# Edge layers of a graph network: dot product with the edge vector on features, vector messages as one outer product, new step orders, no filler matmuls

## The diff under test

The vector features of an edge are multiplied by its own edge vector (`along`: `fv_y = fv * ys`) before the weights, so that the dot product becomes part of one matmul and `msg_d` has one block of columns in place of three. Vector messages from scalars are one broadcast outer product (`outer`) over both tiles, and `combine` adds the products with the first edge component for all 161 columns at once. For that the two PSUM banks of a lane are one tensor. `along` runs on VectorE in the first layer and on GpSimd in the others. The matmuls with the lane's own rows (`self_s`, `self_v`) move from `add_up` to `messages`; a new ScalarE step `keep_into` takes over part of `keep_attr`, with its waits for the scatter and the store. SyncE loads `ys` as a fourth transfer of `load`. Each layer has an `order` and a `part` of its own, and the six filler matmuls of a lane are gone.

```diff
-    w["msg_d"] = sb(f"edge{l}_msg_d", [V, 3 * (1 + S)])
+    w["msg_d"] = sb(f"edge{l}_msg_d", [V, 1 + S])
...
+            ("ys", [V, LANES, W], F32),
+            ("fv_y", [V, LANES, W], F32),
+            ("attr_now", [P, LANES, J], F32),
...
-    part = 10.70
-    early = 4.0
-    order = [("load", 0.0), ("keep_attr", 0.0), ("keep_busy0", 1.41), ("turn_attr", 2.9),
...
-             ("scatter", 33.1), ("store_new", 33.1)]
-    order = [("load_dst", 0.0)] + [(step, begin + early) for step, begin in order]
-
-    fill = [(3, 1, 6)]
+    part = (8.60, 8.60, 8.30)[l]
+    order = [
...
+              ("merge", 39.42), ("widen", 39.47), ("scatter", 42.24), ("store_new", 45.17)],
+             [("load_dst", 2.09), ("load", 2.42), ("keep_attr", 3.21), ("roots", 5.58), ("root_attr", 7.35),
+              ("turn_attr", 7.48), ("mask", 7.7), ("normalize", 7.88), ("copy_attr", 9.07), ("turn_src", 10.21),
+              ("copy_src", 13.27), ("gather_next", 14.81), ("turn_dst", 16.02), ("hidden1", 16.21),
+              ("copy_dst", 16.39), ("linear", 17.51), ("activate1", 18.08), ("copy_linear", 19.4),
+              ("keep_into", 19.75), ("weights", 21.03), ("along", 21.87), ("products", 22.35), ("messages", 24.74),
+              ("outer", 25.17), ("add_self", 27.45), ("combine", 29.44), ("add_up", 30.14), ("copy_sums", 31.43),
+              ("limit_count", 32.77), ("invert", 33.59), ("part_attr", 33.73), ("half_factor", 35.16),
+              ("whole_factor", 36.65), ("add_messages", 38.16), ("measure", 40.19), ("merge", 40.74),
+              ("widen", 41.42), ("store_new", 44.84), ("scatter", 48.82)],
...
+              ("scatter", 55.15)]][l]
...
+    def along_y(eng, n, i):
+
+        eng.wait_ge(t["act"][n], count_at(t, i + 1, "act", "linear_copied"))
...
+        eng.tensor_tensor(e["fv_y"][:, n, :], e["fv"][:, n, :], e["ys"][:, n, :], ALU.mult
+                          ).then_inc(t[along][n], 1)
...
+                sp.dma_start(e["ys"][:, n, :], y_t[:, bass.ds(i * ROWS + W * n, W)].unsqueeze(0).broadcast_to([U, 3, W])
                              ).then_inc(attrs_loaded[n], 16)
...
-                one(v.tensor_tensor(e["p3"][:, n, :], b[0:V, W:2 * W], e["fv"][:, n, :], ALU.mult), n)
-
-            def combine(k):
...
+                one(v.tensor_tensor(e["p3"][:, n, :], b[0:V, W:2 * W], e["fv_y"][:, n, :], ALU.mult), n)
+
+            def outer(n, i):
+
+                v.wait_ge(t["pe"][n], count_at(t, i + 1, "pe", "messages"))
+                own = slice(J * n, J * n + J)
+                v.tensor_tensor(e["msg"][:, n, :, 1 + VS:1 + X].rearrange("p j (w c) -> p j w c", c=3),
+                                pairs[n][0:P, :, 0:U].unsqueeze(3).broadcast_to([P, J, U, 3]),
+                                e["y"][:, own, 1:4].unsqueeze(2).broadcast_to([P, J, U, 3]), ALU.mult)
+                one(v.tensor_copy(e["msg"][:, n, :, 0:1 + S], pairs[n][0:P, :, U + 1 + X:U + 2 + X + S]), n)
+
+            def combine(n, i):
+
+                after(i, n, "outer")
+                for j in range(J):
+                    ins = v.scalar_tensor_tensor(e["msg"][:, n, j, 0:1 + X], banks[2 * n + j][0:P, U:U + 1 + X],
+                                                 e["y"][:, J * n + j, 0:1], e["msg"][:, n, j, 0:1 + X],
+                                                 ALU.mult, ALU.add)
+                one(ins, n)
...
             def keep_attr(n, i):
...
-                act.wait_ge(scattered[n], 16 * J * i + 16)
-                gate(act, t)
...
+            def keep_into(n, i):
+
+                act.wait_ge(scattered[n], 16 * J * i + 16)
+                gate(act, t)
...
+                one(act.activation(e["new"][:, n, :, A:A + 1], e["attr_now"][:, n, :].unsqueeze(2), ACT.Copy), n)
...
-                    ins = pe.matmul(bank[0:P, 193:388], e["p3"][:, n, c], w["msg_d"][:, :], start=True, stop=True)
...
+                    pe.matmul(bank[0:P, U + 1 + X:U + 2 + X + S], e["p3"][:, n, c], w["msg_d"][:, :],
+                                    start=True, stop=True)
+                    pe.matmul(bank[0:P, OWN:OWN + VS], e["ds_t"][:, n, c], w[f"self_s{l}"][0:S + 1, :],
+                              start=True, stop=True)
...
+            def add_up(n, i):
+                wait("dve", n, i, "combined")
+                wait("dve", n, i, "self_added")
+                wait("act", (n - 1) % LANES, i if n else i - 1, "sums_copied")
+                one(run_sums(pe, e, banks, n, M), n)
```

More of the change, by code:

```diff
@@ L893, in edge_weights @@
         r_wav = raw("wa_v", [V, 1], wa[S:S + U, :].unsqueeze(1).broadcast_to([U, 3, 1]))
-    w["msg_a"] = sb(f"edge{l}_msg_a", [128, 1 + S + U])
+    w["msg_a"] = sb(f"edge{l}_msg_a", [128, U + 1 + VS])
     w["msg_c"] = sb(f"edge{l}_msg_c", [V, V])
-    w["msg_d"] = sb(f"edge{l}_msg_d", [V, 3 * (1 + S)])
+    w["msg_d"] = sb(f"edge{l}_msg_d", [V, 1 + S])
     with nc.Block() as block:
@@ L921, in _ @@
                                 last_factor, None, ALU.mult)
-            v.tensor_scalar(w["msg_a"][0:S, 1:1 + S], r_ss[0:S, :], fan, None, ALU.mult)
-            v.tensor_scalar(w["msg_a"][S:128, 1 + S:1 + S + U], r_vs[S:128, :], fan, None, ALU.mult)
+            v.tensor_scalar(w["msg_a"][S:128, 0:U], r_vs[S:128, :], fan, None, ALU.mult)
+            v.tensor_scalar(w["msg_a"][0:S, U + 1:U + 1 + S], r_ss[0:S, :], fan, None, ALU.mult)
+            v.tensor_scalar(w["msg_d"][:, 1:1 + S], r_sv[:, :], fan * 3 ** -0.5, None, ALU.mult)
             if wa is not None:
-                v.tensor_scalar(w["msg_a"][0:S, 0:1], r_wa[:, :], fan, None, ALU.mult)
+                v.tensor_scalar(w["msg_a"][0:S, U:U + 1], r_wa[:, :], fan, None, ALU.mult)
+                v.tensor_scalar(w["msg_d"][:, 0:1], r_wav[:, :], fan * 3 ** -0.5, None, ALU.mult)
             for c in range(3):
[L927 to L933, removed]
+                v.tensor_scalar(w["msg_c"][:, :].rearrange("p (w c) -> p c w", c=3)[:, c, :], r_vv[:, :],
+                                w["mod3"][:, c:c + 1], fan, ALU.mult, ALU.mult)
     return basis, hid
@@ L1098, in edges_layer @@
     ordered_view = [None if x is None else x.rearrange("(t p) f -> p t f", p=P) for x in ordered]
-    two = ["hidden2"] * (l == 0), ["activated2"] * (l == 0)
-    factors = [["half_factor"], ["count", "inverse", "part", "half_factor"], []][l]
-    t = lane_steps(sem, f"edges{l}",
[L1102 to L1108, removed]
@@ L1122, in edges_layer @@
-    order = [("load_dst", 0.0)] + [(step, begin + early) for step, begin in order]
-    fill = [(3, 1, 6)]
+    part = (8.60, 8.60, 8.30)[l]
+    order = [
+             [("load", 0.05), ("turn_attr", 3.8), ("copy_attr", 3.97), ("normalize", 5.62), ("keep_attr", 5.73),
+              ("gather_next", 8.01), ("load_dst", 8.42), ("mask", 9.36), ("turn_src", 9.91), ("hidden1", 12.06),
+              ("copy_src", 13.56), ("activate1", 13.58), ("turn_dst", 14.64), ("hidden2", 15.11),
+              ("activate2", 16.58), ("copy_dst", 17.59), ("linear", 18.48), ("copy_linear", 20.09),
+              ("weights", 21.05), ("along", 21.86), ("products", 22.25), ("keep_into", 24.44), ("messages", 26.65),
+              ("outer", 27.85), ("add_self", 28.63), ("combine", 28.65), ("add_up", 31.71), ("copy_sums", 33.34),
+              ("half_factor", 34.89), ("whole_factor", 36.18), ("add_messages", 37.09), ("measure", 38.85),
+              ("merge", 39.42), ("widen", 39.47), ("scatter", 42.24), ("store_new", 45.17)],
[8 more added lines that the diff above has]
+              ("widen", 41.42), ("store_new", 44.84), ("scatter", 48.82)],
+             [("load", 0.09), ("load_dst", 7.07), ("keep_attr", 9.04), ("roots", 13.37), ("root_attr", 15.2),
+              ("mask", 15.38), ("normalize", 17.03), ("turn_src", 17.12), ("turn_attr", 17.76), ("copy_src", 18.64),
+              ("copy_attr", 19.65), ("turn_dst", 19.74), ("copy_dst", 20.07), ("hidden1", 20.48), ("linear", 22.26),
+              ("activate1", 23.64), ("copy_linear", 24.84), ("along", 25.55), ("weights", 26.32),
+              ("gather_next", 27.72), ("keep_into", 28.07), ("products", 29.5), ("messages", 31.94), ("outer", 34.2),
+              ("add_self", 35.27), ("combine", 35.4), ("add_up", 37.33), ("copy_sums", 37.76),
+              ("whole_factor", 40.45), ("add_messages", 42.0), ("measure", 42.82), ("merge", 46.0), ("widen", 47.46),
+              ("scatter", 55.15)]][l]
@@ new lines, in edges_layer @@
+    done = {"pe": {"turn_attr": "attr_turned", "turn_src": "src_turned", "hidden1": "hidden1", "turn_dst": "dst_turned",
+                   "hidden2": "hidden2", "linear": "linear", "weights": "weights", "messages": "messages",
+                   "add_up": "summed"},
+            "act": {"keep_attr": "attr_kept", "copy_attr": "attr_copied", "copy_src": "src_copied",
+                    "activate1": "activated1", "copy_dst": "dst_copied", "activate2": "activated2",
+                    "copy_linear": "linear_copied", "keep_into": "into_kept",
```

(73 more changed lines are left out.)

33 lines of the change are left out of this document (22 added, 11 removed).

## The program it belongs to

```python
f_s, f_v = _fctp_scalar_attr(xs, xv, Wl1_0, Wl1_1, a)
h = jax.nn.gelu(edge_scalar_attr @ Wfc1 / np.sqrt(8.0))
h = jax.nn.gelu(h @ Wfc2 / np.sqrt(64.0))
w = h @ Wfc3 / np.sqrt(64.0)
w0, w1, w2, w3 = (w[:, :64], w[:, 64:128], w[:, 128:160], w[:, 160:192])
gs, gv = f_s[edge_src], f_v[edge_src]
y0, y1 = edge_attr[:, 0], edge_attr[:, 1:4]
mid0 = w0 * gs * y0[:, None]
mid1 = w3 * jnp.einsum('euc,ec->eu', gv, y1) * INV_SQRT3
mid2 = (w1 * gs)[:, :, None] * y1[:, None, :]
mid3 = w2[:, :, None] * gv * y0[:, None, None]
seg = lambda x: jax.ops.segment_sum(x, edge_dst, num_segments=N) * inv
mid_s = jnp.concatenate([seg(mid0), seg(mid1)], axis=1)
mid_v = jnp.concatenate([seg(mid2), seg(mid3)], axis=1)
out_s = mid_s @ Wl2_s * (a / np.sqrt(96.0))[:, None]
out_v = jnp.einsum('nuc,uw->nwc', mid_v, Wl2_v) * (a / np.sqrt(96.0))[:, None, None]
alpha = mid_s @ Wa * (a / np.sqrt(96.0))[:, None]
res_s, res_v = sc_s + alpha * out_s, sc_v + alpha[:, :, None] * out_v
# and then: x = _layernorm(x + res)
```

## Where the time went without the edit

| | before |
|---|---|
| median of 3 runs | 9245.86 us (9240.2 to 9255.14) |
| profiled execution, own time | 9231.65 us |
| its span | 9229.7 us |
| TensorE (PE) busy | 7975.6 us, 86% |
| VectorE (DVE) busy | 7893.8 us, 86% |
| ScalarE (ACT) busy | 4512.2 us, 49% |
| GpSimd (POOL) busy | 5351.4 us, 58% |
| mean granted TensorE clock | 0.943 |
| first store of new rows, layer 1 | at 3009.0 us |
| first load of ordered rows, layer 2 | at 4042.4 us |
| last copied sums, layer 3 | at 6358.0 us |

### One profiled run, no edit

One profiled execution on the slowest core, in us unless ns is written; L12 is line 12 of the kernel. 1 busy time (PEld: TensorE's weight loads), 2 busy tenths in 40 slices (PEclk: granted clock), 3 DMA queues, 4 the chain that ended last, 5 costly groups with the idle time before them and its releaser, 6 DMA issues. The chain is left out here.

```text
span 9229.7 us, 233025 instructions
## 1 busy us (share of the span) xinstructions
PE 7975.6 (86%) x55923; PEld 7281.8 (79%) x55923; DVE 7893.8 (86%) x39248; ACT 4512.2 (49%) x17307; POOL 5351.4 (58%) x6708
## 2 busy tenths in 40 slices
PE   7999999999998999978888688885788788783998
PEld 7999999999997888867666577774777777773998
DVE  7999999999997888868888688885888888887998
ACT  5888888888886333323322233331222222221554
POOL 4666666666666777755555455554444444441777
PEclk9999999999998999989999899997888888886999
DMA  3444444444443333322222222221111111111222
GB/s 96 141 139 141 139 141 138 140 139 141 137 141 106 76 77 77 77 61 68 68 68 68 58 58 57 57 57 37 39 39 39 40 40 39 39 40 39 82 82 68
DMA packets 1015944, 758.92 MB, mean 82 GB/s; under 512 B 459290, under 2 KB 975598, under 8 KB 1015168
## 3 DMA queue, kind: packets, MB, share of 16 engines
q1 hardware_dynamic: 737920, 458.36, 18.7%
q0 software_dynamic: 164352, 162.20, 7.2%
q10 hardware_dynamic: 112896, 130.11, 3.9%
HBM read 362.07 MB, written 393.72 MB: 82 GB/s over the span
## 5 line engine op out<-in xcount | busy, mean ns | idle before, releaser
L751 ACT ACTIVATE nodes_x<-nodes_z 128x161 f32<-128x161 f32 x2352 | 983.7, 422 | 288.3 <-DVE nodes_z L675 286.0
L134 PE MATMUL bank<-ident 128*128 128x128 f32 x6800 | 1046.8, 306 | 59.0 <-PEq L898 59.0
L134 PEld LDWEIGHTS bank<-ident 128*128 128x128 f32 x6800 | 1010.1, 221 | 103.9 <-issue 59.5
L1218 POOL DMA_INDIRECT table<-edge_new,edge_into_now x600 | 732.5, 1221 | 565.5 <-issue 514.3
L829 PE MATMUL bank<-self_v,nodes_v_t 128*128 128x98 f32 x4704 | 980.0, 290 | 0.0
L1186 POOL DMA_INDIRECT edge_rows<-table,edge_ends_now x416 | 519.6, 1249 | 598.2 <-DVE edge_carry L1071 532.4
L827 PE MATMUL bank<-self_s,nodes_s_t 128*128 128x65 f32 x4704 | 838.2, 260 | 4.9 <-ACT nodes_v_t L741 3.5
L675 DVE SCALAR_TENSOR_TENSOR nodes_z<-bank,nodes_z 128x162 f32<-128x162 f32 x2352 | 795.9, 379 | 48.9 <-PE bank L829 38.2
L827 PEld LDWEIGHTS bank<-self_s,nodes_s_t 128*128 128x128 f32 x4704 | 747.7, 193 | 40.2 <-issue 12.7
L1452 ACT ACTIVATE edge_sums<-bank 125x163 f32<-125x163 f32 x600 | 151.1, 304 | 1284.1 <-PE bank L1540 1284.1
L829 PEld LDWEIGHTS bank<-self_v,nodes_v_t 128*128 128x128 f32 x4704 | 719.5, 193 | 0.0
(11 more groups left out here) (498 smaller groups left out, 29621.3 us busy)
## 6 DMA issues: line engine op xcount, KB each, us to landing
table<-nodes_z SPq DMA_DIRECT2D x784, 164.0 KB, 1.8
nodes_z<-rows SPq DMA_DIRECT2D x392, 164.0 KB, 2.7
table<-nodes_z ACTq DMA_DIRECT2D x392, 164.0 KB, 2.8
out<-nodes_res ACTq DMA_DIRECT2D x392, 160.0 KB, 1.8
nodes_v_t<-x_t SPq DMA_DIRECT2D x392, 96.0 KB, 2.1
edge_dst_row<-dst SPq DMA_DIRECT2D x300, 122.1 KB
ordered<-edge_new SPq DMA_DIRECT2D x200, 160.2 KB
edge_rows<-ordered SPq DMA_DIRECT2D x200, 160.2 KB
```

What stands on the lines that cost most here:

```text
L134: pe.matmul(banks[2 * ((n + lead) % LANES) + odd][:, 0:128], w["ident"][:, :], w["ident"][:, :], start=True, stop=True)
L751: ins = act.activation(x3[:, k, :], z[:, l + 1, k, 0:X], ACT.Square, bias=z[:, l + 1, k, MEAN:MEAN + 1], scale=-1.0, accum_out=total[:, l, ...
L1218: p.indirect_dma_start(target, bass.IndirectOffsetOnAxis(ap=e["into_now"][:, k:k + 1], axis=0), e["new"][:, n, j, :], None, bounds_check=n ...
```

## Forecast, written ahead of the run

VectorE was taken to bound the edge layers before, TensorE after; savings of 130 + 250 + 210 = 590 us, less about 30 for deeper pipelines, gave 9246 - 560 = 8686 us, predicted as 8690 us, range 8550 to 8870.

## Timing with the edit

Run time went down by 5.2%.

The changed kernel takes 8763.32 us (median of 3 runs, 8760.51 to 8782.68) against 9245.86 us: a ratio of 0.9483, with a 95% interval of 0.9458 to 0.9507. The profiled execution took 8763.32 us, its span is 8761.6 us, and the mean granted TensorE clock fell from 0.943 to 0.924.

What follows compares the result with a forecast made beforehand.

Steps and rivals of the forecast that it cites:

- VectorE sets the pace before: Edge layers before the change: VectorE busy 328 of 400 us in the second layer, a lane costing 11.5 us.
- The work for each lane: Edge layers: VectorE falls from 9.4 to about 6.7 us a lane; TensorE loses 1.46 us fillers, about 0.4 us `msg_d`.
- TensorE becomes the bound, near 8.8, 9.0 and 8.7 us: Edge layers after the change: TensorE, 85 to 90% busy, sets these lane periods; GpSimd close behind in the first layer.
- The clock without fillers: TensorE's clock drops throughout: a lane about 12 us, the kernel 9600 us; slower by over 0.2% had chance 0.04.
- The sum: Whole kernel: three edge layers save 130 + 250 + 210 = 590 us, about 30 given back: 9246 - 560 = 8686 us.
- 30 us for longer pipelines: Edge layers: deeper pipelines, last step beginning at 45 to 55 us instead of 37, give back about 30 us.

## Review

### Why the prediction was right in its number, and where its reasons failed

The forecast was 8690 us, 556 us less than before; measured were 8763 us, 482 less, inside the range. Its account of the work was sound in the main, its account of what holds a lane was not. That the number came near is in part luck: limits that it had not counted left a lane at 9.3, 9.8 and 9.0 us, close to the 8.8, 9.0 and 8.7 us that it took for TensorE.

*VectorE sets the pace before.* This is the step that failed. In the second and third layer no engine's work set it, but a loop in the fixed order of two engines: VectorE's steps from the root factors to the finished moments, GpSimd's two scatters, its roots for the next lane, and VectorE again. With the new arithmetic alone, on the old plan and with the edge product on VectorE, VectorE had 1.6 us a lane less to do in the second layer (264.7 us / 34 against 328.4 / 35) and the loop still took 11.61 us, against 11.60; that layer took 1235 us against 1209. The wait of 53.5 us in 400 for GpSimd's roots, which the prediction quoted as VectorE's idle time, was the closing of that loop. What held the first layer before was not tried; TensorE with its fillers was busy 95% there, VectorE 87%.

*What made the kernel faster* differs by layer. The three gained 95, 193 and 193 us. The new step orders alone, without fillers and with the old arithmetic, gained 128 us in the second and 97 in the third and lost 353 in the first; the new arithmetic alone gained 65 us in the first and lost 25 and 31 in the others. So in the second and third layer, where 386 of the 481 us lie, the main cause is the step order. (The missing fillers are at most a small part of it: with three of them back in the changed kernel the second layer took 3 us longer and the third 23.) In the second it puts the scatter 7.4 us behind the end of the moments instead of 0.35, and behind the next roots instead of ahead of them, which takes it out of the loop. GpSimd's idle time ahead of its two scatters fell with that from 92.3 us to 22.3 in 400, the 0.3 us that follow any transfer; before (4200 to 4600 us), then after (4300 to 4700 us):

```profile
L1218 POOL DMA_INDIRECT table<-edge_new,edge_into_now x69 | 84.1, 1219 | 92.3 <-issue 92.3
```

```profile
L1253 POOL DMA_INDIRECT table<-edge_new,edge_into_now x82 | 103.9, 1267 | 22.3 <-issue 18.7 <-ACT edge_v_t L1474 2.1 <-ACT edge_dv_t L1474 1.5
```

With the loop open the lighter arithmetic counts: with the old one VectorE was busy 89% of a stretch in the second layer and a lane took 10.3 us, with the new it is busy 76% and a lane takes 9.8. (That VectorE's share of it matters, and not TensorE's shorter messages, is argued from these shares and not shown.) The two layers got the other 161 us from both changes together. In the first layer the arithmetic alone carries 65 of the 95 us, and the new order is good only with it: with the old combine steps the sums wait for the last of them. The prediction counted only the work and had neither.

*The work for each lane.* The product of 192 elements took 355 ns, the copy of 130 282 ns, the two combines (of 162 elements) 376 ns each: 1.39 us, where 1.5 was estimated. VectorE's whole lane came to 303.3 us / 41 = 7.4 us in the second layer instead of 6.7. The sum took the lengths of records off a busy time in which overlapping records count once: the old products of a lane, 3.1 + 1.1 = 4.2 us by its figures, lie within 3.45 us (4405.43 to 4408.88 in the trace of before). With the arithmetic alone, where VectorE's other instructions kept their lengths (the carry mask of 250 elements 346 ns, 344 before), a lane came to the same 7.4 us without the 0.4 of the edge product.

*TensorE becomes the bound, near 8.8, 9.0 and 8.7 us.* It did not. TensorE was busy 91, 85 and 85%, near the forecast 85 to 90%, but at granted clocks of 0.91, 0.95 and 0.98 its lane took 8.5, 8.3 and 7.6 us instead of about 8, 7.4 and 7.4 (for the first layer the prediction's own rows give 7.7). In the first layer GpSimd holds the lane: the prediction put it at 7.3 us, by busy time, and left out the 0.30 us that stand between two indirect transfers, 1.8 us a lane for six. With the two gathers of destination rows replaced by one plain load of as many other rows the lane took 7.8 us and the kernel 8631 us. In the second layer SyncE's order holds it: its queue waited for one lane's finished rows before it loaded the next lane's. With that store placed behind the loads the kernel took 8668 us, and about 44 lanes ended in 400 us of the layer instead of 41. What holds the third layer stays open; its longest wait after the change, 5300 to 5700 us, is ScalarE's for the load of the destination rows:

```profile
ACT edge_key_now L1449 <- DMA edge_rows<-ordered: 115.9, 33, 5.5
```

*The clock without fillers* was named as the way to a slower kernel. It did fall, to 0.91, 0.95 and 0.98 in the three stretches. In the first two layers that cost nothing that shows: with three fillers back it stood at 0.95 and 0.99 there, and the two took 1988.1 us against 1987.1. In the third the fillers brought it to 1.00 and the layer took 23 us longer; what the clock costs there is not separated from the fillers' own time.

*The sum.* The three layers were to save 130, 250 and 210 us and saved 95, 193 and 193; 30 us for longer pipelines were taken off and are contained in what was measured. The first two fell short by 35 and 57 us, and there the bound was mis-set: the runs that lifted it made the first layer 145 us and the second 79 us shorter, more than was missing.

### What to carry to other kernels

Where engines run fixed orders, look for the loop before counting work: follow one lane's waits from engine to engine until they close, and compare the length of the round with the period, in two layers whose steps differ. Work outside that loop costs nothing while it fits into the wait it lies in; it begins to count when the loop is open. A new step order laid out for other durations can lose more than it brings, as in the first layer here, so read a run stage by stage and not only by its total, and keep each stretch inside one stage. For an engine that issues transfers, add the gap behind each (0.30 us here) to its busy time before calling it free. Not all idle time labelled issue is that gap: the 2.4 us ahead of each lane's scatter before the change were a wait for VectorE.

### What the runs showed of the hardware that was not expected

In the first layer after the change an indirect transfer of 125 rows holds GpSimd for 1.24 to 1.25 us, and the next follows 0.30 us later, so that six set a period of 9.3 us; SyncE's issue of a plain load of 250 rows takes 0.27 us. The page "DMA: Bandwidth & Descriptors" of the Trainium skill, section "SWDGE vs HWDGE vs iDMA", says that software on GpSimd computes the descriptors of its transfers and that hardware emits those of SyncE's, with a faster setup. The rows agree with that and show only the lengths.

One of VectorE's own instructions was held by indirect transfers, and whether it was depended on when it started. The carry mask of 250 elements took 338 ns on average in the first layer before and 478 ns after. After the change it took 0.33 to 0.35 us in 20 of 43 lanes (3400 to 3800 us) and 0.41 to 0.72 us in 23. Those 23 all started 0.57 to 0.94 us after the start of a transfer, and all ended 0.08 to 0.16 us after its end; the others started within 0.50 us of a transfer's start or after its end. One of either kind:

```profile
3408.99 1.20 POOL L1221 DMA_INDIRECT edge_rows<-rows,edge_ends_now  x1 [0.30 <-issue]
3409.56 0.72 DVE L1071 TENSOR_SCALAR edge_carry<-edge_dst_row,edge_key_now 125x250 f32<-125x250 int32 x1
...
3437.05 1.25 POOL L1221 DMA_INDIRECT edge_rows<-rows,edge_ends_now  x1 [0.30 <-issue]
3437.35 0.34 DVE L1071 TENSOR_SCALAR edge_carry<-edge_dst_row,edge_key_now 125x250 f32<-125x250 int32 x1
```

With four transfers a lane in place of six it was held in 12 of 51 lanes and took 411 ns on average. How busy GpSimd is does not decide it: in the third layer, with GpSimd busy 308 us of 400, the mask kept 340 ns, and it started 0.43 to 0.48 us after a transfer's start in 44 of 45 lanes. The page "SBUF — State Buffer" of the Trainium skill, section "SBUF: two separate sides", describes a pair of ports that VectorE in some modes and GpSimd lock against each other for a whole instruction. That the held masks end with the transfer fits a lock; that masks in its first half microsecond are not held does not fit one over the whole transfer, and no run took the lock by itself.

TensorE without a filler ran at a granted clock of 0.99 where its own work filled 99% of a stretch of the first layer (with the plain load in place of two gathers), and at 0.91 where it waited for GpSimd (91% busy); its work for a lane was 7.7 us there and 8.5 us here. A bound priced at the clock of a waiting engine was too high in this case.
